# A fused linear-recurrence and top-2 expert block: the last two groups of phase 1 interleaved with the first two expert tiles

## The diff under test

The pipeline of every engine ends after step 7. The first tile of expert 0 is prepared inside step 7, one half (k) at a time. What steps 8 and 9 did, and the last router call of step 7, stands in a function `drain(t, hc)` on each engine, called after chunk hc of tile t of expert 0; GpSimd does its part between step 7 and the first output rows, and scatters group 7 after those of tile 0. In the expert stage the gate product has one PSUM bank (2) instead of two, the value product banks 3 and 5 by turns (in the very first tile only 3), the down product banks 4 and 1, and `prepare` uses one bank (0) twice, after chunk 5 and after chunk 7. TensorE waits for the GELU of the chunk before ahead of a gate product. Expert 0 calls `drain` on every tile; only those named in it act.

```diff
-PREPARE = 6
+PREPARE = (5, 7)
...
-        up = [bank[2:4], bank[5:7]]
-        yb = [bank[4], bank[7]]
+        tr = bank[0]
+        up_gate = bank[2]
+        yb = [bank[4], bank[1]]
+        def up_value(e, t, hc):
+            return bank[3] if hc % 2 == 0 or (e, t) == (0, 0) else bank[5]
...
                 if Dg:
                     end_scatter(i.plus(-2), 1)
-            pipeline(pool, step)
+            pipeline(step)
+            powers2(last_group, 0)
+            scatter(before_last, 0, HT)
+            powers2(last_group, 1)
+            end_scatter(before_last, 0)
+            scatter(before_last, HT, TILES)
+            end_scatter(before_last, 1)
             for h in range(2):
...
+                    if (e, t) == (0, 0):
+                        scatter(last_group, 0, TILES)
+                        for h in range(2):
+                            end_scatter(last_group, h)
...
+                if i.value == G - 1:
+                    wait(act, q_done, i, 4, 2)
+                    prepare(0, 0, 0)
...
+                if i.value == G - 1:
+                    prepare(0, 0, 1)
...
+            def drain(t, hc):
+                if (t, hc) == (0, 0):
+                    exponent(before_last)
+                if (t, hc) == (0, 6):
+                    normalise2(last_group, 0)
+                if (t, hc) == (0, 7):
+                    read_t2(last_group, 0)
+                if (t, hc) == (0, 8):
+                    normalise2(last_group, 1)
+                if (t, hc) == (0, 9):
+                    read_t2(last_group, 1)
+                if (t, hc) == (1, 0):
+                    exponent(last_group)
...
+                    if (e, t) == (0, 0):
+                        for h in range(2):
+                            act.wait_ge(x1_stored[h], 16 * G)
                     for j in range(FJ):
                         if j == 0:
...
+            def drain(t, hc):
+                if (t, hc) == (0, 0):
+                    shift(before_last)
+                if (t, hc) == (0, 1):
+                    softmax(before_last)
+                    choose(before_last, 0)
+                if (t, hc) == (0, 2):
+                    choose(before_last, 1)
+                    residual(last_group, 0)
+                if (t, hc) == (0, 3):
+                    statistics2(last_group, 0)
+                if (t, hc) == (0, 4):
+                    place(before_last)
+                if (t, hc) == (0, 5):
+                    factors2(last_group, 0)
+                    residual(last_group, 1)
+                if (t, hc) == (0, 6):
+                    statistics2(last_group, 1)
+                if (t, hc) == (0, 7):
+                    factors2(last_group, 1)
+                if (t, hc) == (0, 10):
+                    shift(last_group)
+                if (t, hc) == (1, 0):
+                    softmax(last_group)
+                if (t, hc) == (1, 1):
+                    choose(last_group, 0)
+                    choose(last_group, 1)
+                if (t, hc) == (1, 3):
+                    place(last_group)
...
-            def prepare(e, t):
+            def prepare(e, t, k):
                 p = t % 2
-                pe.wait_ge(rows_loaded[p], 16 * FT // 2 * e + 16 * (t // 2 + 1))
-                for k in range(KD):
-                    for j in range(FJ):
-                        last = pe.transpose(tA[k][:, j * P:(j + 1) * P], rows2[:, p, j, k * P:(k + 1) * P], ident[:, :])
-                    last.then_inc(ft, 1)
+                if k == 0:
+                    pe.wait_ge(rows_loaded[p], 16 * FT // 2 * e + 16 * (t // 2 + 1))
+                else:
+                    pe.wait_ge(fx_lo, KD * FT * e + KD * t + k)
+                for j in range(FJ):
+                    last = pe.transpose(tr[:, j * P:(j + 1) * P], rows2[:, p, j, k * P:(k + 1) * P], ident[:, :])
+                last.then_inc(ft, 1)
...
+                if i.value == G - 1:
+                    wait(pe, split_lo, i, 4, 4)
+                    prepare(0, 0, 0)
                 if B:
                     projection(i, 1, 0)
...
+                if i.value == G - 1:
+                    prepare(0, 0, 1)
...
-                if i.value == G:
-                    prepare(0, 0)
-                if C:
+                if C and i.value < G - 1:
                     route(i.plus(-1), 1)
-            pipeline(pe, step)
+            pipeline(step)
+            def drain(t, hc):
+                if (t, hc) == (0, 0):
+                    route(before_last, 1)
+                if (t, hc) == (0, 1):
+                    transpose_back(last_group, 0)
+                if (t, hc) == (0, 3):
+                    transpose_back(last_group, 1)
+                    count(before_last)
+                if (t, hc) == (0, 7):
+                    transpose2(last_group, 0)
+                if (t, hc) == (0, 8):
+                    route(last_group, 0)
+                if (t, hc) == (0, 9):
+                    transpose2(last_group, 1)
+                if (t, hc) == (0, 10):
+                    route(last_group, 1)
+                if (t, hc) == (1, 2):
+                    count(last_group)
             pe.wait_ge(w_split0, HC)
             pe.wait_ge(z_done, 4 * G)
-            pe.wait_ge(x2nT_done, 4 * G)
...
-                user = c - 2 if hc >= 2 else c - hc - HC + max(q for q in range(HC) if q % 2 == hc)
+                if e + t + hc > 0:
+                    pe.wait_ge(gelu_done, HC * FT * e + c)
+                for m, (wp, xp) in enumerate(PARTS):
+                    for k in range(KD):
+                        at = k * P
+                        last = pe.matmul(lines(up_gate[:, :]), (whi, wlo)[wp][:, hc, at:at + P],
+                                         lines((xThi, xTlo)[xp][:, t % 2, k, :]),
+                                         start=m == 0 and k == 0, stop=m == 2 and k == KD - 1)
+                last.then_inc(up0, 1)
+                if (e, t) == (0, 0):
+                    user = c - 1
+                elif hc >= 2:
+                    user = c - 2
+                else:
+                    user = c - hc - HC + max(q for q in range(HC) if q % 2 == hc)
                 pe.wait_ge(mul_done, HC * FT * e + user + 1 + FREE_MUL)
-                for w, done in ((0, up0), (1, up1)):
-                    for m, (wp, xp) in enumerate(PARTS):
-                        for k in range(KD):
-                            at = (w * KD + k) * P
-                            last = pe.matmul(lines(up[hc % 2][w][:, :]), (whi, wlo)[wp][:, hc, at:at + P],
-                                             lines((xThi, xTlo)[xp][:, t % 2, k, :]),
-                                             start=m == 0 and k == 0, stop=m == 2 and k == KD - 1)
-                    last.then_inc(done, 1)
+                if (e, t, hc) == (0, 1, 1):
+                    pe.wait_ge(x2nT_done, 4 * G)
+                for m, (wp, xp) in enumerate(PARTS):
+                    for k in range(KD):
+                        at = (KD + k) * P
+                        last = pe.matmul(lines(up_value(e, t, hc)[:, :]), (whi, wlo)[wp][:, hc, at:at + P],
+                                         lines((xThi, xTlo)[xp][:, t % 2, k, :]),
+                                         start=m == 0 and k == 0, stop=m == 2 and k == KD - 1)
+                last.then_inc(up1, 1)
...
-                        if hc == PREPARE and (t < FT - 1 or not last):
-                            prepare(*(e, t + 1) if t < FT - 1 else (e + 1, 0))
+                        if hc in PREPARE and (t < FT - 1 or not last):
+                            prepare(*(e, t + 1) if t < FT - 1 else (e + 1, 0), PREPARE.index(hc))
+                        if e == 0:
+                            drain(t, hc)
                         if hc >= 2:
                             down_chunk(e, t, hc - 2)
```

More of the change, by code:

```diff
@@ L290, in xslot, with pipeline @@
             return xring[:, bass.ds(at, n * D)]
-        def pipeline(eng, stage_fn):
-            for i in range(-2, G + 2):
+        def pipeline(stage_fn):
+            for i in range(-2, G):
                 stage_fn(Turn(i))
+        before_last, last_group = Turn(G - 2), Turn(G - 1)
         def live(i, ahead):
@@ L428, in _ @@
             slots_are_empty(Turn(FT - 1))
-            for i in range(G - 2, G + 1):
+            for i in range(G - 2, G):
                 step(Turn(i))
@@ L448, in _ @@
             load_rows(0, 0)
+            step(Turn(G))
             sync.wait_ge(w_split0, HC)
@@ L533, in step @@
                 first = first_chunks.get(i.value, ())
-                before_last = i.value == G - 1
                 for hc in first[0:len(first) // 2]:
@@ L541, in step @@
                     powers1(i.plus(2))
-                if before_last:
-                    powers2(i, 0)
                 if Dg:
                     scatter(i.plus(-2), HT, HT + 1)
-                if B and not before_last:
+                if B and i.value < G - 1:
                     powers2(i, 0)
@@ L551, in step @@
```

(70 more changed lines are left out.)

## The program it belongs to

```python
h = rmsnorm(layernorm(x)) * gamma                 # per row of 256
q, kv, a = split(h @ w_qkva.T)                    # 256 -> 3 x 256
x = x + q * scan(sigmoid(a), kv)                  # y[n] = a[n]*y[n-1] + kv[n], along 1024
xs = layernorm(x).reshape(8, 1024, 256)           # 8 groups of 1024 rows
logits = xs @ router_w                            # 8 experts
dispatch, combine = gating_top2(logits, C=256)    # top-2, at most 256 rows per group and expert
hidden = gelu(rows_of_expert @ w0) * (rows_of_expert @ w1)   # 256 -> 1368
out = x + combine(hidden @ wo)                    # 1368 -> 256
```

## Baseline

| what | value |
| --- | --- |
| time, median of 3 | 1753.13 us (1751.12 to 1754.0) |
| profiled execution: time, span | 1751.03 us, 1749.3 us |
| PE busy, of the span | 1685.4 us (96%) |
| DVE, ACT, POOL busy | 833.0, 713.7, 388.6 us |
| chain that ended last, by engine | PE 87%, DVE 5%, POOL 4% |
| PE busy and granted clock, 225 to 250 us | 23.19 of 25.00 us, 0.99 |
| the same, 250 to 275 us | 17.18 of 25.00 us, 0.64 |
| the same, 275 to 300 us | 16.23 of 25.00 us, 0.69 |
| the same, 465 to 1700 us | 1235.00 of 1235.00 us, 1.00 |

### Its profile

How to read it: one execution, slowest core, us unless ns; L and a number is a source line. 1 busy time by engine, 2 the same in 40 slices (tenths; PEclk the granted TensorE clock), 3 DMA queues, 4 the chain that set the end, 5 groups by cost and what they waited for, 6 DMA issues and landing times.

```text
span 1749.3 us, 25482 instructions
## 1 busy us (share of the span) xinstructions
PE 1685.4 (96%) x10284; PEld 1508.1 (86%) x10284; DVE 833.0 (48%) x1672; ACT 713.7 (41%) x1236; POOL 388.6 (22%) x310
## 2 busy tenths in 40 slices
PE   5989986999999999999999999999999999999997
PEld 4778776899899999888998988989989989989986
DVE  5888875333633363335433443345334533353332
ACT  4655543333533353334433443344334433353332
POOL 3366766411111101111111111111111111111111
PEclk9998996999999999999999999999999999999999
DMA  9346523211411151115111421132113311241111
GB/s 313 129 171 226 194 102 128 62 21 24 116 25 23 23 118 25 25 25 115 31 25 25 105 41 25 25 88 58 25 25 79 67 25 25 57 90 16 33 13 13
DMA packets 112318, 120.76 MB, mean 69 GB/s; under 512 B 14472, under 2 KB 99912, under 8 KB 112200
## 3 DMA queue, kind: packets, MB, share of 16 engines
q1 hardware_dynamic: 87624, 85.29, 16.4%
q0 software_dynamic: 24576, 33.83, 11.3%
HBM read 59.84 MB, written 59.24 MB: 68 GB/s over the span
## 4 chain that ended last, share of the span: by engine, by line
PE 87%; DVE 5%; POOL 4%; ACT 2%; issue 2%; DMA 1%; SPq 0%; POOLq 0%; ACTq 0%; DVEq 0%
PE bank L1156 54%; PE bank L1172 28%; PE bank L1020 3%; POOL slots L522 3%; PE bank L1096 2%; DVE y L783 1%; POOL pw L506 1%; PE bank L1066 1%; DVE st L803 1%; DVE z L789 0%; POOL sc L510 0%; POOL out L571 0%; DVE xring L796 0%; ACT xn L594 0%; DVE xTlo L775 0%
## 5 line engine op out<-in xcount | busy, mean ns | idle before, releaser
L981 DVE TENSOR_TENSOR y<-bank,sig 128x512 f32<-128x512 f32 (+1 forms) x352 | 243.2, 691 | 572.6 <-PE bank L1156 562.6
L571 POOL DMA_INDIRECT out<-xring x128 | 200.9, 1570 | 1221.3 <-ACT xring L726 1189.8
L709 ACT ACTIVATE hhi<-y 128x512 fp32r<-128x512 f32 (+1 forms) x352 | 222.3, 631 | 525.5 <-DVE y L981 525.5
L1156 PE MATMUL bank<-xThi,whi 128*128 128x512 f32 x1408 | 426.2, 383 | 0.0
L1156 PE MATMUL bank<-xTlo,whi 128*128 128x512 f32 x1408 | 425.4, 382 | 0.0
L1156 PE MATMUL bank<-xThi,wlo 128*128 128x512 f32 x1408 | 423.8, 381 | 0.0
L1172 PE MATMUL bank<-whi,hhi 128*128 128x256 f32 (+1 forms) x1408 | 389.7, 277 | 0.0
L1172 PE MATMUL bank<-wlo,hhi 128*128 128x256 f32 (+1 forms) x1408 | 387.9, 275 | 0.0
L1172 PE MATMUL bank<-whi,hlo 128*128 128x256 f32 (+1 forms) x1408 | 387.5, 275 | 0.0
L984 DVE TENSOR_TENSOR hlo<-y,hhi 128x512 fp32r<-128x512 f32 (+1 forms) x352 | 243.3, 691 | 245.4 <-ACT hhi L709 245.4
L703 ACT ACTIVATE sig<-bank 128x512 f32<-128x512 f32 (+1 forms) x352 | 209.3, 595 | 290.8 <-PE bank L1156 290.6
(11 more groups left out here) (110 smaller groups left out, 1060.2 us busy)
## 6 DMA issues: line engine op xcount, KB each, us to landing
stage<-in_L_ffn_w_kernel SPq DMA_DIRECT2D x160, 128.0 KB, 3.0
slots<-fill SPq DMA_DIRECT2D x32, 520.0 KB, 6.3
xring<-slots SPq DMA_DIRECT2D x32, 520.0 KB, 3.5
stage<-in_L_ffn_wo_kernel SPq DMA_DIRECT2D x80, 128.0 KB, 3.0
xring<-in_L_attn_x SPq DMA_DIRECT2D x16, 512.0 KB, 4.4
out<-xring SPq DMA_DIRECT2D x16, 512.0 KB, 3.6
slots<-rows,sloti POOLq DMA_INDIRECT x128, 3.5
out<-xring POOLq DMA_INDIRECT x128, 3.8
```

The source lines that it names most:

```text
L571: pool.indirect_dma_start(out_rows, bass.IndirectOffsetOnAxis(idx, 0), ysb[:, t % 2, j, :], None, compute_op=ALU.add).then_inc(added, 16)
L709: act.activation(hhi[0:n, hc % 3, :], hf[0:n, hc % 2, :], ACT.Copy).then_inc(h_hi, 1)
L981: dve.tensor_tensor(hf[0:n, hc % 2, :], up[hc % 2][1][0:n, :], gel[0:n, hc % 2, :], ALU.mult).then_inc(mul_done, 1)
L1156: last = pe.matmul(lines(up[hc % 2][w][:, :]), (whi, wlo)[wp][:, hc, at:at + P], lines((xThi, xTlo)[xp][:, t % 2, k, :]), start=m == 0 and ...
```

## Forecast, written ahead of the run

TensorE was taken to bound the kernel, busy without a gap in the expert stage, so only the seam between the stages could give time: 33 - 12 + 1.5 - 3 - 1.5 = 18 us less, so 1735 us, range 1730 to 1743.

## Measured

Slower: a run takes 0.79% more time than it did.

The changed kernel takes 1765.64 us (median of 8 runs, 1763.71 to 1766.57), the kernel before, measured beside it, 1751.34 us (1749.97 to 1754.0). The ratio is 1.0079, with a 95% interval of 1.0068 to 1.009: slower by 14 us. The profiled execution took 1766.84 us, with a span of 1765.1 us.

A forecast was written before the change was run, and what follows sets the result against it.

The forecast's parts named there:

- the start of the expert stage: Seam between the stages: first expert matmul at about 258 us instead of 290.9, 33 us earlier.
- waits among the interleaved chunks: Interleaved chunks, where VectorE gets up to 3 us more per chunk of 4 us: 1.5 us lost.
- the interleaved tiles: First expert tiles: 12 us of moved work, 1.5 us given back, 1.5 us of waits; 12 us growth.
- moved work: TensorE among the expert chunks: router calls, transposes and counts jumped over come back, together 12.1 us at full clock.
- given back by the clock: First 36 expert matmuls: 8.0 us instead of 9.60 with no idle ahead of them, 1.5 us gained.
- one gate bank: First chunk of an expert: gate waits for the GELU before it, about 0.4 us for 7 experts, 3 us.
- a stop in every chunk: Slower case: single gate bank stops TensorE 0.1 us in each of 352 chunks, 35 us, about 1767 us; slower: 0.03.

The follow-up runs named there:

- the experiment: The changed kernel with SyncE's row loads of tiles 0 and 1 issued before the stores of groups 6 and 7: 1743.89 us, ratio 0.9954 to the kernel before.

## Review

### Why the prediction was wrong

**The main cause.** The changed kernel is slower because the row loads of the first two expert tiles stand in SyncE's queue behind stores of x1 that wait for residuals, and the change lets TensorE ask for these rows (at 243.2 and 300.1 us) before those residuals are done (245.5 and 304.3). TensorE waited 8.1 us in step 7 and 10.2 us in tile 0 for rows whose loads could have been issued some 20 and 80 us earlier (at 224.2 us in the experiment, against 246.1 and 304.9). With both loads issued ahead of those stores, and nothing else changed, the kernel took 1743.89 us, where the changed kernel took 1765.64 and the kernel before 1752.91 beside it (1751.34 beside the changed one).

**The step that failed: the start of the expert stage.** The forecast put it at 258 us, 33 us earlier than before, from TensorE's work alone: two preparation transposes, one transpose of group 6 and the last z. It had no term for the rows and took them to be there. In the kernel before, SyncE issued the first row load only at 266.3 us, behind all stores of x1 (its timeline: start us, us, instruction):

```profile
215.07 51.00 SPq L360 DMA_DIRECT2D out<-xring  x5
266.29 126.52 SPq L440 DMA_DIRECT2D xring<-slots  x4
```

That was early enough for preparation transposes at 281.1 us, so TensorE never waited for it; but it is later than the forecast start of 258. The change moved the preparation into step 7, and the load of tile 0 only ahead of the last store, not ahead of the one of group 6. Measured, the start was at 273.0 us; with the loads early it was at 262.0. Half of the 4 us that still miss are a slow stretch in phase 1 in that execution (step 7 began at 232.3 instead of 230.0 us); the others are short waits of the preparation for its splits on VectorE (1.1 and 0.7 us), which the forecast left out. With a second gate bank from expert 1 on besides the early loads, in an execution where step 7 began at 229.8 us, the start was at 259.5.

**Missed in the same way: tile 0.** The forecast allowed 1.5 us for waits among the interleaved chunks. The wait for the rows of tile 1 alone was 10.2 us, since the store ahead of its load waits for the residual of group 7, now placed after chunk 5. With that load alone moved ahead of the store of group 7, the kernel took 1755.0 us instead of 1765.64.

**Right in kind, too small: the interleaved tiles.** The forecast had 12 us of moved work, 1.5 us given back by the clock and 1.5 us of waits, 12 us of growth in all. With the loads early, tiles 0 and 1 together grew by 16.8 us: TensorE was busy 12.2 us longer and idle 4.6 us. The idle time is a wait of 2.33 us for a GELU behind two table loads, 1.8 us for a residual late on VectorE and 0.5 us for a top-2 mask, 3.1 us more than the 1.5 allowed. The busy time is 1.6 us more than the forecast's 10.6 (12.1 of work less the 1.5 given back), and about 1.5 us of it are slow matmuls behind the wait for the GELU. The forecast weighed ScalarE's and VectorE's work but neither the table loads nor the order in which VectorE's results come. With the loads early and the exponential of the last two groups replaced by a copy, tile 1 shrank by 2.2 us.

**Right in kind, too small: one gate bank.** The forecast was 0.4 us at the start of each expert, 3 us. It was 0.7 us each, 4.9 us. At expert 1 the second gate product comes 0.50 us later behind the first than before, of which the profile counts 0.32 us as a wait. A second gate bank from expert 1 on brought back 4.1 us. The slack in all other chunks held: tiles 2 and 3 of expert 0 took 91.9 us before and after, so the way in which the forecast let the kernel end slower, a stop in every chunk, did not happen.

**The sum.** The forecast was 18 us less, and the span of the changed kernel was 15.8 us more. Of these 34 us, 15 are the start of the expert stage (273.0 instead of 258 us), 17 the growth of tiles 0 and 1 (28.9 instead of 12 us) and 1.9 the gate bank. With the loads early the span was 7.4 us less than before: 18, less 4 for the start, 4.7 for the interleaved tiles and 1.9 for the gate bank. So even without the queue's order the forecast would have been about twice too good.

### What to carry to other kernels

When a consumer is moved forward in one engine's program, follow each of its inputs back to the queue that issues it, and look at what stands ahead of it there: a load behind a store that waits for a result inherits that wait. While such an order costs nothing, no wait in the profile shows it. The queue's own timeline does: compare the time at which the load is issued now (266.3 us here) with the time at which the moved consumer will want it. An exponential put between two GELUs cost ScalarE two table loads (2.86 us with the exponential itself). They cost TensorE next to nothing in tile 0, where it had other work ahead of the product that needs the delayed GELU, and 2.33 us in tile 1, where it had none.

### What the runs showed that was not expected

The Trainium skill ("Trainium Architecture — The Big Picture", section "Inside one NeuronCore") says that each engine has its own instruction stream and that streams meet only through semaphores. The traces agree, and show what that means for a queue which only issues DMAs: between 289.63 and 304.7 us SyncE had two stores to issue, the second of which had to wait, and behind them a load that needed neither, while TensorE was idle from 300.1 to 310.3 us.

A wait as short as 2.3 us was followed by slow matmuls in the execution with both loads early: the pairs of matmuls behind it took 1.22, 1.05 and 1.05 us instead of 0.60, as at the lower of TensorE's two clock levels (1.2 instead of 2.4 GHz). Behind the same wait in the changed kernel the first two pairs took 0.71 and 0.60 us, and the next four 0.99 to 1.06. With only the row load of tile 1 early none of the six pairs was slow, but the 12 down matmuls behind the next wait, of 1.96 us, took 2.73 us, where 1.37 is usual. So the same short wait was followed by slow matmuls at once, 1 us later, or not before the next wait.

```profile
327.24 1.22 PE L1255 MATMUL bank<-xThi,whi 128*128 128x512 f32 x2 [2.33 <-ACT sig L734]
328.26 1.05 PE L1255 MATMUL bank<-xTlo,whi 128*128 128x512 f32 x2
329.11 1.05 PE L1255 MATMUL bank<-xThi,wlo 128*128 128x512 f32 x2
```

Phase 1, the same program up to step 7, did not take the same time in each profiled execution: the first projection of group 7 began at 230.0 us in the kernel before and 229.8 with two gate banks, but at 232.9 in the changed kernel and 232.3 with both loads early, where the last projection of group 6 had begun at half clock (its first pair took 1.20 us instead of 0.69). Some 2 to 3 us of any difference between two single traces here are of that kind.
